# A first pass over the context in 64-row TensorE tiles, with the sums' scores issued inside the projection rounds

**Trace summary.** One profiled execution on the slowest core, in us unless ns is written; L12 is line 12 of the kernel. 1 busy time (PEld: TensorE's weight loads), 2 busy tenths in 40 slices (PEclk: granted clock), 3 DMA queues, 4 the chain that ended last, 5 costly groups with the idle time before them and its releaser, 6 DMA issues. The chain is left out here.

```text
span 1576.5 us, 23638 instructions
## 1 busy us (share of the span) xinstructions
PE 1508.9 (96%) x8658; PEld 869.0 (55%) x8658; DVE 1240.5 (79%) x1876; ACT 1021.3 (65%) x1343; POOL 411.2 (26%) x225
## 2 busy tenths in 40 slices
PE   6899999999999999999999999999999965999998
PEld 4566666666666554444443444444445732799995
DVE  6877676776767869999998999999876878476664
ACT  3466666666666768888888888888726941244441
POOL 5564545636447010502100400100004420100002
PEclk9999999999999999999999999999999987899999
DMA  6354444444444455456646444545247045399994
GB/s 234 131 189 141 174 174 142 179 153 167 165 157 160 126 142 129 120 129 189 158 114 153 114 127 114 127 114 128 61 54 161 2 159 223 127 340 349 360 333 140
DMA packets 119777, 254.57 MB, mean 161 GB/s; under 512 B 10152, under 2 KB 26536, under 8 KB 115184
## 3 DMA queue, kind: packets, MB, share of 16 engines
q1 hardware_dynamic: 117632, 248.35, 51.1%
q0 software_dynamic: 1408, 4.46, 0.9%
q10 hardware_dynamic: 624, 0.27, 0.1%
HBM read 182.26 MB, written 61.34 MB: 155 GB/s over the span
## 5 line engine op out<-in xcount | busy, mean ns | idle before, releaser
L800 ACT ACTIVATE att_pr<-b_sc 128x1024 f32<-128x1024 f32 x512 | 479.9, 1037 | 82.9 <-PE b_sc L700 82.2
L850 DVE TENSOR_TENSOR att_tot<-att_tot,att_pr 128x2048 f32<-128x2048 f32 x184 | 427.3, 2322 | 21.6 <-ACT att_pr L800 3.4
L519 DVE CUSTOM_DVE_ANT_0 ctx_size<-ctx_tot,ctx_size 128x512 f32<-128x512 f32 x512 | 333.0, 688 | 127.2 <-PE ctx_tot L430 124.1
L481 ACT ACTIVATE ctx_size<-ctx_dif 128x1024 f32<-128x1024 f32 x256 | 262.5, 1025 | 120.0 <-PE ctx_dif L430 120.0
L700 PE MATMUL b_sc<-g_stacks,att_kst 98*128 98x512 f32 x1024 | 298.5, 422 | 1.9 <-DMA att_kst<-keys_scratch 1.7
L700 PEld LDWEIGHTS b_sc<-g_stacks,att_kst 98*128 98x128 f32 x1024 | 174.7, 189 | 192.2 <-ACT att_pr L800 143.2
L714 PE MATMUL b_o<-att_pr,att_val 128*32 128x512 f32 x2048 | 258.4, 602 | 0.9 <-issue 0.9
L430 PE MATMUL ctx_dif<-ctx_k_dif,f_q_hi 32*128 32x512 f32 x512 | 128.2, 497 | 5.8 <-DVE ctx_best L519 4.5
L430 PE MATMUL ctx_tot<-ctx_k_sum,f_q_hi 32*128 32x512 f32 x512 | 127.8, 497 | 0.0
L86 PE MATMUL f_proj<-f_wv_hi,g_stacks 128*128 128x512 f32 x320 | 120.5, 420 | 0.0
L86 PE MATMUL f_proj<-g_stacks,f_wk_hi 128*128 128x512 f32 x352 | 119.4, 420 | 0.3 <-DVE f_k_lo L211 0.3
(11 more groups left out here) (314 smaller groups left out, 2177.2 us busy)
## 6 DMA issues: line engine op xcount, KB each, us to landing
m_w<-in_W SPq DMA_DIRECT2D x30, 2048.0 KB, 10.1
att_kst<-keys_scratch SPq DMA_DIRECT2D x192, 256.0 KB, 4.0
f_raw<-in_ctx SPq DMA_DIRECT2D x32, 1024.0 KB, 6.0
keys_scratch<-f_k_hi SPq DMA_DIRECT2D x32, 512.0 KB, 2.8
keys_scratch<-f_k_lo SPq DMA_DIRECT2D x32, 512.0 KB, 3.2
values_scratch<-ctx_v SPq DMA_DIRECT2D x32, 512.0 KB, 3.4
att_val<-values_scratch SPq DMA_DIRECT2D x64, 256.0 KB, 2.7
rows_scratch<-mix_blank SPq DMA_DIRECT2D x1, 3840.0 KB, 24.1
```

The costliest lines, as they stand in the source:

```text
L481: act.activation(size[:, i % ABS, :], dif[:, :], ACT.Abs).then_inc(s_size, 1)
L519: dve.tensor_tensor_reduce(out=size[:, i % ABS, r * CH:(r + 1) * CH], in0=tot[i % 2][:, r * CH:(r + 1) * CH], in1=size[:, i % ABS, r * CH: ...
L800: act.activation(pr[:, T % SLOTS, 2 * s:2 * s + 2, :], sc[(2 * T + s) % PAIRS][:, :].rearrange("p (j q) -> p j q", j=2), ACT.Exp, scale=SC ...
L850: dve.tensor_tensor(tot[b % 2][:, :, :], so_far, pr[:, T % SLOTS, :, :], ALU.add).then_inc(s_add, 1)
```

**Starting point.**

- Time, median of 3 runs: 1578.51 us (1577.28 to 1579.73)
- Profiled execution, span: 1576.5 us
- PE matmul busy: 1508.9 us (96%), 8658 instructions
- PE weight loads busy: 869.0 us (55%), 8658 instructions
- VectorE busy: 1240.5 us (79%)
- ScalarE busy: 1021.3 us (65%)
- GpSimd busy: 411.2 us (26%)
- DMA: 254.57 MB, mean 161 GB/s
- From 100 to 500 us, in each 100 us: PE 100.00, PEld 61.1 to 61.4, DVE 70.4 to 75.6, ACT 63.7 to 64.4 us busy; granted clock 1.00

**Computes.**

```python
q = split_heads(layernorm(x) @ Wq.T + bq)      # 16 heads of 32, 512 rows
k = split_heads(ctx @ Wk.T + bk)               # 8192 context rows
v = split_heads(ctx @ Wv.T + bv)
scores = einsum('bhnd,bhmd->bhnm', q, k) * 32 ** -0.5
attn = softmax(scores, axis=-1)                # the kernel takes each row's maximum in a first pass
x = x + (attn @ v) @ Wo.T + bo                 # then self attention and experts, outside the change
```

**Modification.** The projections' 128-row rounds become two matmuls of 64 rows each: the lower rows of projection o-1 and the upper rows of projection o are issued in turn, in one round, into two of now three projection banks (in the preparation too, where the projections themselves stay whole). The scores use 64 rows (two heads) instead of 32: the queries are kept twice, each copy with the heads of one parity set to zero, made in the preparation with a mask (parity). The sums' scores of a step are issued in the middle of its rounds instead of beside the differences' scores, into three single banks instead of two double ones. The rounds become 1476 instead of 1464, since the first and the last go over one projection alone, and there are 228 wide steps. The order of the heads within a step changes with the tiles.

```diff
@@ -128,10 +128,11 @@
         rstd = sb("rstd", [P, NT])
         h = sb("h", [P, NT, D])
         hT = sb("hT", [P, DC, N])
+        q_both = sb("q_both", [P, G, N], F32R)
         tp = [pb(f"tp{i}", [P, N]) for i in range(2)]
         qp = [pb(f"qp{i}", [P, N]) for i in range(2)]
         x_in, wq_in, wk_in, wv_in, small_in = (sem(n) for n in ("x_in", "wq_in", "wk_in", "wv_in", "small_in"))
-        s_const, s_ident = sem("const"), sem("ident")
+        s_const, s_ident, s_parity = sem("const"), sem("ident"), sem("parity")
         s_stats, s_var, s_std, s_rstd, s_h = sem("stats"), sem("var"), sem("std"), sem("rstd"), sem("h")
         s_tp, s_hT, s_q, s_qT, s_qhi, s_qlo, s_whi, s_wlo = (
             sem(n) for n in ("tp", "hT", "q", "qT", "qhi", "qlo", "whi", "wlo"))
@@ -163,6 +164,11 @@
                                base=0, pattern=[[-1, P]], channel_multiplier=1).then_inc(s_ident, 1)
             pool.memset(c.ones[:, :], 1.0).then_inc(s_const, 1)
             pool.wait_ge(s_const, 1)
+            pool.memset(c.parity[:, :], 0.0).then_inc(s_parity, 1)
+            pool.wait_ge(s_parity, 1)
+            for j in range(HG):
+                pool.memset(c.parity[HD * j:HD * j + HD, j % 2:j % 2 + 1], 1.0).then_inc(s_parity, 1)
+            pool.wait_ge(s_parity, 1 + HG)
             split_chunk(pool, c, 0)
 
             split_chunk(pool, c, 1)
...
@@ -201,18 +207,22 @@
             dve.wait_ge(s_whi, 1)
             dve.tensor_tensor(c.wk_lo[:, :, :], w_raw["wk"][:, :, :], f32(c.wk_hi[:, :, :]), ALU.subtract).then_inc(s_wlo, 1)
 
+            dve.wait_ge(s_parity, 1 + HG)
             for g in range(G):
                 dve.wait_ge(s_qT, g + 1)
-                dve.tensor_copy(c.q_hi[:, g, :], h[:, g, :]).then_inc(s_qhi, 1)
+                dve.tensor_copy(q_both[:, g, :], h[:, g, :]).then_inc(s_qhi, 1)
                 dve.wait_ge(s_qhi, g + 1)
-                dve.tensor_tensor(c.q_lo[:, g, :], h[:, g, :], f32(c.q_hi[:, g, :]), ALU.subtract).then_inc(s_qlo, 1)
+                dve.tensor_tensor(c.q_lo[:, g, :], h[:, g, :], f32(q_both[:, g, :]), ALU.subtract).then_inc(s_qlo, 1)
+                for odd in range(2):
+                    dve.tensor_scalar(c.q_hi[odd][:, g, :], f32(q_both[:, g, :]), c.parity[:, odd:odd + 1], None,
+                                      ALU.mult).then_inc(s_qlo, 1)
             for g in range(G):
                 dve.wait_ge(c.k_hi_done, g + 1)
-                dve.scalar_tensor_tensor(out=c.k_lo[:, g, :], in0=c.proj[g % 2][:, :], scalar=c.bk[:, g:g + 1],
+                dve.scalar_tensor_tensor(out=c.k_lo[:, g, :], in0=c.proj[g % 3][:, :], scalar=c.bk[:, g:g + 1],
                                          in1=f32(c.k_hi[0][:, g, :]), op0=ALU.add, op1=ALU.subtract).then_inc(c.k_lo_done, 1)
             dve.wait_ge(c.k_hi_done, G + 1)
             dve.wait_ge(c.k_lo_out[0], 16)
-            dve.scalar_tensor_tensor(out=c.k_lo[:, 0, :], in0=c.proj[0][:, :], scalar=c.bk[:, 0:1],
+            dve.scalar_tensor_tensor(out=c.k_lo[:, 0, :], in0=c.proj[G % 3][:, :], scalar=c.bk[:, 0:1],
                                      in1=f32(c.k_hi[1][:, 0, :]), op0=ALU.add, op1=ALU.subtract).then_inc(c.k_lo_done, 1)
 
         @block.tensor
...
@@ -287,7 +297,10 @@
     FIRST = KT + 2
     WHOLE = 3 * DC
     WIDE, NARROW = WHOLE // 2, WHOLE // 3
-    CUT = (WHOLE * (len(ITEMS) * KT - FIRST) - NARROW * (STEPS - 1)) // (WIDE - NARROW)
+    MADE = WHOLE * (len(ITEMS) * KT - FIRST)
+    ROUNDS = MADE + WHOLE
+    CUT = (ROUNDS - NARROW * (STEPS - 1)) // (WIDE - NARROW)
+    TOT = 3
     ABS = 3
     kinds = [kind for kind, _ in ITEMS for _ in range(4)]
 
@@ -299,17 +312,13 @@
 
         return WIDE * min(i, CUT) + NARROW * max(i - CUT, 0)
 
-    def pieces(i):
-
-        at, end = begun(i), min(begun(i + 1), WHOLE * (len(ITEMS) * KT - FIRST))
-        while at < end:
-            stop = min(end, at - at % WHOLE + WHOLE)
-            yield FIRST + at // WHOLE, at % WHOLE, at % WHOLE + stop - at
-            at = stop
+    def rounds(i):
+
+        return range(begun(i), min(begun(i + 1), ROUNDS))
 
     def finished(i):
 
-        return [o for o, _, end in pieces(i - 1) if end == WHOLE] if i else []
+        return [FIRST + n // WHOLE - 1 for n in rounds(i - 1) if n % WHOLE == WHOLE - 1 and n >= WHOLE] if i else []
 
     with ExitStack() as stack:
         sb, pb, _ = allocators(nc, stack, "ctx")
@@ -326,11 +335,11 @@
         size = sb("size", [P, ABS, 2 * CH])
         best = sb("best", [P, H * NT, BLOCKS])
         dif = pb("dif", [P, 2 * CH])
-        tot = [pb(f"tot{i}", [P, 2 * CH]) for i in range(2)]
+        tot = [pb(f"tot{i}", [P, CH]) for i in range(TOT)]
         s_out, k_hi_done, k_lo_done = c.s_out, c.k_hi_done, c.k_lo_done
         v_done, s_pair, s_dif, s_size, s_tot, s_max, s_best, s_stack = (
             sem(n) for n in ("v_done", "pair", "dif", "size", "tot", "max", "best", "stack"))
-        k_hi_out, k_lo_out, s_pair0 = c.k_hi_out, c.k_lo_out, sem("pair0")
+        k_hi_out, k_lo_out, s_pair0, s_upper = c.k_hi_out, c.k_lo_out, sem("pair0"), sem("upper")
         v_out = [sem(f"v_out{w}") for w in range(2)]
         nc.clear_and_free_semaphores(c.spent)
         c.spent = used
@@ -350,9 +359,10 @@
 
             def queries(half):
 
-                for place_, part in ((0, f32(c.q_hi[:, :, :])), (1, f32(c.q_hi[:, :, :])), (2, c.q_lo)):
+                for place_ in range(3):
                     for j in range(HG):
                         heads = slice(H // 2 * half + j, H // 2 * half + H // 2, HG)
+                        part = f32(c.q_hi[j % 2][:, :, :]) if place_ < 2 else c.q_lo
                         sp.dma_start(f32(c.stacks[HD * place_:HD * place_ + HD, heads, :]),
                                      part[HD * j:HD * j + HD, 2 * half:2 * half + 2, :]).then_inc(s_stack, 16)
 
@@ -399,41 +409,63 @@
 
         @block.tensor
         def _(pe):
-            def project(o, begin, end):
-                kind, n = ITEMS[o // 4]
-                b, at, out = o // 4 % RING, o % 4, proj[o % 2][:, :]
-                if begin == 0:
-                    if at == 0:
-                        pe.wait_ge(c.s_lo, o // 4 + 1)
-
-                    if kinds[o - 2] == "k":
-                        pe.wait_ge(k_lo_done, count("k", o - 1))
-                    else:
-                        pe.wait_ge(v_done, count("v", o - 1))
-                ks = range(DC)
+            def operands(o, rows):
+
+                kind = ITEMS[o // 4][0]
+                b, at = o // 4 % RING, o % 4
                 cols = slice(at * P, at * P + P)
                 if kind == "k":
-                    first = [(c.wk_hi[:, k, cols], c.wk_lo[:, k, cols]) for k in ks]
-                    second = [(hi[b][:, k, :], lo[b][:, k, :]) for k in ks]
+                    return ([(c.wk_hi[rows, k, cols], c.wk_lo[rows, k, cols]) for k in range(DC)],
+                            [(hi[b][rows, k, :], lo[b][rows, k, :]) for k in range(DC)])
+                return ([(hi[b][rows, k, cols], lo[b][rows, k, cols]) for k in range(DC)],
+                        [(c.wv_hi[rows, k, :], c.wv_lo[rows, k, :]) for k in range(DC)])
+
+            def bank_free(o):
+
+                if o % 4 == 0:
+                    pe.wait_ge(c.s_lo, o // 4 + 1)
+                if kinds[o - 3] == "k":
+                    pe.wait_ge(k_lo_done, count("k", o - 2))
                 else:
-                    first = [(hi[b][:, k, cols], lo[b][:, k, cols]) for k in ks]
-                    second = [(c.wv_hi[:, k, :], c.wv_lo[:, k, :]) for k in ks]
-                mm = split_product(pe, out, first, second, begin, end)
-                if end == WHOLE:
-                    mm.then_inc(s_out, 1)
+                    pe.wait_ge(v_done, count("v", o - 2))
+
+            def half_product(o, half, n):
+
+                rows = slice(P // 2 * half, P // 2 * half + P // 2)
+                first, second = operands(o, rows)
+                (ah, al), (bh, bl) = first[n // 3], second[n // 3]
+                left, right = ((ah, bh), (ah, bl), (al, bh))[n % 3]
+                mm = pe.matmul(proj[o % 3][:, :], left, right, start=(half == 0 and n == 0),
+                               stop=(half == 1 and n == WHOLE - 1))
+                if n == WHOLE - 1:
+                    mm.then_inc(s_out if half else s_upper, 1)
+
+            def project(n):
+
+                o, at = FIRST + n // WHOLE, n % WHOLE
+                if n < MADE:
+                    if at == 0:
+                        bank_free(o)
+                    half_product(o, 0, at)
+                if n >= WHOLE:
+                    if at == 0:
+                        pe.wait_ge(s_upper, o - FIRST)
+                    half_product(o - 1, 1, at)
 
             def scores(i, out, keys, done):
 
-                m, g, t, half = place(i)
+                m, g, t, odd = place(i)
                 for r in range(2):
-                    rows = slice(HD * (2 * half + r), HD * (2 * half + r) + HD)
```

(51 more changed lines are left out.)

**Effect.** Faster: a run takes 1.1% less time than it did.

The changed kernel takes 1559.62 us (1557.27 to 1560.15, 4 runs) against 1578.96 us (1577.28 to 1579.73, 4 runs) for the kernel before. The ratio is 0.9886, 95% interval 0.9856 to 0.9917: 19 us faster, about half of what was forecast.

What follows compares the result with a forecast made beforehand. The prediction took TensorE to bound the first pass: 222 wide steps x 0.20 us = -44 us, +3 us for extra rounds, +3 us for masking copies, so 1578.5 - 38 = 1540 us, between 1526 and 1574 us.

Steps and rivals of the forecast that it cites:

- the price of a pair of 64-row matmuls: First pass, TensorE: a pair takes 0.22 to 0.23 us, so a wide step of eight pairs takes 1.82 us.
- ScalarE's loop: First pass: ScalarE's loop over the single bank of differences takes 0.55 us to the start of Abs plus 1.03 us.
- the saving in the first steps: First pass: the 0.20 us saved per step was counted in all 222 wide steps, the first ones included, -44 us.
- TensorE sets the pace of the first pass: First pass over the context: PE is busy without a gap while VectorE, ScalarE and GpSimd wait; a wide step takes 2.02 us.
- Two half rounds share one matmul time: First pass, projections: two 64-row half rounds run side by side in 0.23 us, as the score pairs do.
- Other engines lie just below: First pass: ScalarE's loop is 0.55 plus 1.03 us; VectorE keeps a step of keys from falling under about 1.75 us.
- The masked copies of the queries, +3 us: At the start, VectorE: eight masking copies at 0.69 us each at most, half of it exposed, +3 us.
- The small terms outside: Added costs: 12 extra rounds with half the rows each, +3 us, and eight masking copies at the start, +3 us.

**Why the prediction was right in its direction and wrong in its size.**

The kernel became 19 us faster and not 38. Its gain comes from the passages between tile sizes, which are gone: they held TensorE for 0.40 us in every steady step, and the change pays 0.23 us of it back, since the scores need one matmul time more. The steady step of the first pass fell by 0.116 us, from 2.023 to 1.907, where 0.20 us were forecast. The rest of the miss lies in the first 32 steps, which became 1.6 us longer and not 6.4 shorter. Three terms failed, each for 7 to 9 us: the price of a pair of 64-row matmuls, ScalarE's loop, and the saving in the first steps.

- **TensorE sets the pace of the first pass, and the passages between small tiles and 128-row rounds cost time: right.** With whole 128-row rounds put back between 64-row scores the step was 2.26 us; with four passages in a step instead of two the kernel before took 1754 us and 2.65 us a step; with 32-row scores between 64-row half rounds the step was 2.03 us.
- **Two half rounds share one matmul time: right.** Pairs start every 0.233 us. With both halves of every round on the same 64 rows nothing ran side by side: a step took fourteen matmul times instead of eight. They were of 0.427 us, for the granted clock was 0.50, and the kernel took 2535 us.
- **The price of a pair, 0.2275 us, and with it the step of 1.82 us: too low by 0.04 us a step, about 7.5 us in all.** The prediction read the 0.43 us behind the kernel before's four score matmuls as two pairs of 0.22 us and gave the borders 0.21 us. All four ran at once, started within 0.01 us: with only two of them between rounds, TensorE was still held for 0.43 us. So they filled one matmul time of 0.23 us, and the borders cost 0.40 us. Against that saving stands 0.23 us for the second matmul time of 64-row scores. The split itself didn't enter the forecast, which set eight pairs against the measured 2.02 us, so this misreading nearly cancelled, by luck; what it left in the sum was a price between 0.22 and 0.23 us. The whole rounds in the trace of the kernel before already showed 0.23 us. Eight pairs of 0.233 us are 1.86 us, which the changed kernel reached once ScalarE was out of the way.
- **"Other engines lie just below": wrong for ScalarE, and the step whose mechanism failed most.** The loop from one Abs to the next was priced at 0.55 + 1.03 = 1.58 us, without the 0.60 us in which ScalarE empties a projection's bank ahead of every second Abs. A projection ends with the step, so in every second step ScalarE could begin the Abs only 0.73 us after the differences' scores had been issued (302.87 to 303.60), and ended it, 1.03 us later, at 1.76 us. In a step of 1.86 us the weight loads of the next differences' scores are due at 1.63 us (they run 0.23 us ahead where nothing holds them); they waited for ScalarE, and each such pair of steps became about 0.09 us longer. With the emptying moved behind the Abs the step was 1.860 us and the kernel took 1546.4 us instead of 1559.6; the same edit gave the kernel before nothing (1578.3 against 1579.4 us), as its step of 2.02 us hid the chain. The late Abs cost 0.047 us a step, about 9 us in steps 33 to 224.
- **The saving was counted in all 222 wide steps: wrong in the first 32, where 8 us are missing.** VectorE's sums and differences of the first keys stood behind GpSimd's operations for up to 3.7 us instead of 0.68, and the maxima were late. The changed kernel has room for one step's sums' scores, not two. But its matmuls were idle from 50 to 95 us for hardly longer than the kernel before's (6.9 against 5.6 us); what differs is the clock, at the lower level of 1.2 GHz for 17 us there instead of 7. With those sums and differences made on GpSimd the first 32 steps fell by 12.6 us in the changed kernel and by 7.4 in the kernel before: some 5 us of loss that came with the change, and no lower clock was left in either. How much of the clock's fall is due to the late maxima stays open: the changed kernel's first one began before the long stands, and with both edits, this one and the moved emptying, a fall of 6.8 us came all the same.
- **The masked copies of the queries, +3 us: not seen.** VectorE was busy with them up to 38.6 us, but TensorE did not wait for them. Of the 1.9 us that the preparation was longer, TensorE's clock at the start explains all but some tenths: the first key projection began at 31.75 us instead of 29.52, before the first masked copy (32.22 us) had begun. The kernel before with its sums' scores in the middle, whose preparation is unchanged, began it at 31.47 us in a profile with the same late clock (see the last section).
- **The place of the sums' scores** was given no term, rightly: put back beside the differences' scores they left the time at 1559.0 us.

In sum, the profiles differ by 18.3 us where 38 were forecast. Steps 33 to 224 gave 22.1 us instead of 38.4: about 7.5 of the missing 16 are the price of the pairs, and about 9 the late Abs. The first 32 steps lost 1.6 us instead of gaining 6.4, which is 8 more. The small terms outside came to +2.1 us instead of the forecast +6, some 4 us better.

**What to carry to other kernels.**

In these kernels a TensorE stream that mixes tile sizes paid about 0.4 us per group at its two borders, for 32 and 128, 64 and 128, and 32 and 64 rows alike. Count first how many row tiles of the group run at once, since bringing it to the larger tile may cost more than half of the gain, as here (0.23 of 0.40 us). When the leading engine's step gets shorter, go through the in-order queue of every other engine with all its work in it, not only with the operation of the loop: an emptying placed ahead of a critical operation could be moved behind it here at no cost. VectorE operations with two inputs in SBUF during long GpSimd operations can set a start-up that looks like a TensorE problem.

**What the runs showed of the hardware that was not expected.**

- Four 32-row matmuls of 512 columns in four row groups started within 0.01 us of each other and held TensorE for 0.43 us to the next round, no longer than two of them did. Worked out from this, they took the time of one, 0.23 us.
- With half rounds on one half of the rows alone, TensorE was busy all of the 400 us between 100 and 500 us, and its granted clock was 0.50, 1.2 GHz, throughout. In the kernel before and in the changed one, it was 1.00 in that stretch. The kernel before with its sums' scores in the middle had the lower level too, for 65 us from 54 us on: of its 175 us, some 40 us lie in the first 32 steps (111.2 against 71.9 us), twice the 20 us that its later steps cost more. Why the level stayed low so long is open.
- The lower level at the start ends at different times from run to run, whatever the kernel: the record of the full clock began at 15 to 16 us in some profiled executions and at 20 to 22 us in others. Before it the matmuls of the query projections started each 0.85 us, behind it each 0.43. In the first case ScalarE's first Abs came at 50.4 to 51.5 us, in the second at 51.8 to 53.2 us. Versions of the kernel before and of the changed one stand in both groups. A difference of 2 us between two single profiles can come from this alone.
